# One int32 load of the adjacency in place of two casting loads, in a four-layer graph network

**Profiler page.** How to read it: one execution, slowest core, us unless ns; L and a number is a source line. 1 busy time by engine, 2 the same in 40 slices (tenths; PEclk the granted TensorE clock), 3 DMA queues, 4 the chain that set the end, 5 groups by cost and what they waited for, 6 DMA issues and landing times.

```text
span 182.0 us, 2625 instructions; the slowest of 8 cores (175.5 to 182.0 us)
## 1 busy us (share of the span) xinstructions
PE 142.8 (78%) x881; PEld 103.2 (57%) x881; DVE 131.2 (72%) x394; ACT 112.5 (62%) x235; POOL 37.2 (20%) x48
## 2 busy tenths in 40 slices
PE   7579559966990898777597658859999999999941
PEld 2238339955740665645375435536588787688830
DVE  0840896787589997999999923926788776966882
ACT  3013344699341987999989995761755776566630
POOL 6520400029730000000000023650313222022000
PEclk9955855899697557999969999985899999999997
DMA  5999996000000000000000000000000000000012
GB/s 146 208 180 205 222 303 193 4 0 0 0 0 2 2 4 0 0 0 4 0 0 4 2 5 0 0 0 5 0 0 0 0 4 0 0 0 0 0 39 77
DMA packets 5581, 7.32 MB, mean 40 GB/s; under 512 B 192, under 2 KB 3264, under 8 KB 5568
## 3 DMA queue, kind: packets, MB, share of 16 engines
q0 software_dynamic: 2112, 3.15, 8.3%
q1 hardware_dynamic: 3312, 3.74, 8.0%
q10 hardware_dynamic: 144, 0.27, 0.7%
HBM read 7.68 MB, written 0.52 MB: 45 GB/s over the span
## 4 chain that ended last, share of the span: by engine, by line
PE 41%; DVE 21%; ACT 20%; DMA 9%; issue 5%; POOL 3%; DVEq 0%; POOLq 0%; ACTq 0%
DMA adj_h<-in_adj 9%; ACT probs L404 7%; PE bank L886 6%; DVE probs L603 5%; PE bank L876 4%; PE bank L910 4%; PE bank L1000 4%; ACT pT L413 4%; PE bank L997 3%; PE bank L998 3%; DVE probs L613 3%; PE bank L898 3%; ACT hn L420 3%; PE bank L957 2%; PE bank L983 2%
## 5 line engine op out<-in xcount | busy, mean ns | idle before, releaser
L886 PE MATMUL bank<-ident,probs 128*128 128x128 f32 x160 | 28.4, 312 | 15.8 <-ACT probs L404 15.5
L886 PEld LDWEIGHTS bank<-ident,probs 128*128 128x128 f32 x160 | 20.5, 160 | 23.9 <-issue 14.2
L344 POOL TENSOR_TENSOR rstd<-var_eps,power 128x4 f32<-128x4 f32 x8 | 12.5, 1558 | 97.5 <-DVE var_eps L588 97.5
L404 ACT ACTIVATE probs<-probs,shift 128x512 f32<-128x512 f32 x40 | 28.7, 717 | 3.7 <-DVE shift L632 3.7
L613 DVE SCALAR_TENSOR_TENSOR probs<-spread,s_lift,probs 128x512 f32<-128x512 f32 x40 | 29.6, 743 | 0.0
L603 DVE CUSTOM_DVE_ANT_0 probs<-spread,mask 128x512 f32<-128x512 f32 x40 | 26.8, 685 | 2.4 <-PE bank L886 1.5
L413 ACT ACTIVATE pT<-bank 128x512 f32<-128x512 f32 x40 | 23.3, 592 | 4.7 <-PE bank L886 4.4
L876 PE MATMUL bank<-hT,dst_rep 128*128 128x512 f32 x20 | 13.3, 779 | 1.4 <-ACT hT L390 1.4
L866 PE MATMUL bank<-ident,hn 128*128 128x128 f32 x32 | 6.6, 342 | 8.1 <-DVE hn L595 4.4
L390 ACT ACTIVATE hT<-bank 128x512 f32<-128x512 f32 x8 | 4.8, 596 | 13.2 <-PE bank L866 13.2
L898 PE MATMUL bank<-values,pT 128*128 128x128 f32 x64 | 9.8, 306 | 2.0 <-DVE x L662 1.9
(11 more groups left out here) (149 smaller groups left out, 309.4 us busy)
## 6 DMA issues: line engine op xcount, KB each, us to landing
adjt_i<-in_adj_t SPq DMA_DIRECT2D x2, 1024.0 KB, 19.1
edges<-in_adj POOLq DMA_DIRECT2D x2, 1024.0 KB, 16.0
adj_h<-in_adj POOLq DMA_DIRECT2D x2, 512.0 KB, 19.8
weights_sb<-in_weights SPq DMA_DIRECT2D x1, 579.0 KB, 9.5
xin<-in_x SPq DMA_DIRECT2D x2, 256.0 KB, 4.8
out<-pT SPq DMA_DIRECT2D x2, 256.0 KB, 2.3
weights_sb<-in_weights ACTq DMA_DIRECT2D x1, 261.0 KB, 3.6
```

Of the source, the lines that this page charges most:

```text
L344: g.tensor_tensor(p.rstd[:], p.var_eps[:], power[:], op=ALU.pow).then_inc(p.rstd_ready, 1)
L404: s.activation(row, row, ACT.Exp, bias=p.shift[:, head, c:c + 1], accum_out=p.den[:, head, c:c + 1]).then_inc(p.probs_ready, 1)
L886: last = t.transpose(p.banks[unit % 2][:, j * P:(j + 1) * P], p.probs[:, unit // 4 % 2, unit % 4, j * P:(j + 1) * P], ident[:])
```

**Timings so far.**

- median of 3 runs: 183.15 us (181.37 to 184.02)
- span of the profiled execution (slowest core): 182.0 us; the eight cores 175.5 to 182.0
- TensorE busy: 142.8 us (78%)
- VectorE busy: 131.2 us (72%)
- ScalarE busy: 112.5 us (62%)
- GpSimd busy: 37.2 us (20%)
- software DMA queue / SyncE's queue: 3.15 MB / 3.74 MB
- x, from issue to landing: 4.8 us
- late weights, from issue to landing: 9.5 us
- bf16 adjacency, from issue to landing: 19.8 us
- GpSimd's relu of `hn`, 128x512 float32: 1.50 us
- GpSimd's subtraction `gates_lo`, 128x1536 float32: 3.44 us

**Computes.**

```
x = x + L0(h)   # attention, one head, adj == 0 masked
x = x + L1(h)   # attention, four heads, adj != 1 masked
x = x + L2(h)   # pairwise products, chosen by adj == 1, 2, 3, 4
x = x + L3(h)   # three rounds of a GRU over A = (adj != 0)

L0, L1:  e = leaky_relu(s1[:, None] + s2[None, :]); e = where(mask, -inf, e)
         softmax(e) @ (h W)
L2:      sigmoid(where(adj == 1, leaky(h a0 h^T), ...)) @ h + bias
L3:      m = h @ weight[i]; aggr = A^T @ m; h = gru(aggr, h)
```

**Change tried.** The two casting loads are gone. SyncE's queue loads graph 0's adjacency as int32 in four row blocks behind graph 0's x, and graph 1's in four blocks behind the late weights. The first mask is made block by block (`k0` to `k3`) from int32, the second in one piece into a tile of its own, and ScalarE's count reads the int32 tile. GpSimd has a new step `edges`: it writes 0 or 1 as fp32r over the int32 tile, block by block, once both masks and the count have read it. The tables `TURNS` of all four engines are laid out anew, and ScalarE's order in L2 is changed a little.

```diff
 VECTOR_STEPS = (
-    norm(0, ["stats0"]) + ["mask0", "m0", "m1", "m2", "m3", "src0", "top0", "u0", "below0", "u1", "max0", "u2", "u3", "den0", "rden0"]
+    norm(0, ["stats0"]) + ["k0", "k1", "m0", "k2", "m1", "k3", "m2", "m3", "src0", "top0", "u0", "below0", "u1", "max0", "u2", "u3", "den0", "rden0"]
     + ["add0", "add1"] + norm(1, ["stats1_0", "add2", "stats1_1", "add3", "stats1_2", "stats1_3"]) + ["mask1", "values1", "n0", "n1", "n2", "n3"]
     + [s for c in range(3) for s in
        [f"top{c + 1}", f"v{4 * c}", f"n{4 * c + 4}", f"below{c + 1}", f"v{4 * c + 1}", f"n{4 * c + 5}",
...
 SCALAR_STEPS = (
     rows(0) + ["dst0", "values0", "u0", "u1", "t0", "u2", "t1", "u3", "t2", "t3"] + rows(1) + ["count", "dst1", "dst2", "dst3", "dst4"]
     + [s for n in UNITS1 for s in [f"v{n}"] + [f"q{n - 1}"] * (n > 0) + [f"a{n // 4 - 1}"] * (n > 1 and n % 4 == 1)] + ["q15", "a3"]
-    + rows(2) + ["z0", "z1", "h0", "z2", "h1", "z3", "h2", "h3"]
+    + rows(2) + ["z0", "z1", "z2", "z3", "h0", "h1", "h2", "h3"]
     + ["norm3"] * (3 in NORMS_ON_SCALAR) + rounds(("split", "rows3"), "old", "agg", "hidden_n", "joint_r", "joint_z", "mix", "turn"))
 TENSOR_STEPS = (
     ["rows0", "dst0", "src0", "values0", "t0", "t1", "s0", "t2", "s1", "t3", "s2", "s3", "rows1", "dst1", "values1", "dst2", "dst3", "dst4"]
...
     + ["a3", "r3"]
     + ["rows2", "z0", "z1", "z2", "z3", "kinds", "w0", "w1", "w2", "w3"]
     + rounds(("rows3",), "agg", "hidden_r", "hidden_n", "joint_r", "joint_n", "hidden_z", "joint_z", "turn"))
-GPSIMD_STEPS = ["var0", "var1", "var2", "relu2", "var3", "g0_old", "g1_old", "g2_old"]
+GPSIMD_STEPS = ["var0", "var1", "edges", "var2", "relu2", "var3", "g0_old", "g1_old", "g2_old"]
 ENGINE_STEPS = {"vector": VECTOR_STEPS, "scalar": SCALAR_STEPS, "tensor": TENSOR_STEPS, "gpsimd": GPSIMD_STEPS}
 
 
 TURNS = {
     "vector": (
-        3, 1, 2, 2, 5, 1, 7, 4, 1, 1, 1, 1, 1, 6, 4, 1, 6, 13, 48, 3, 2, 2, 1, 11, 1, 11, 1, 2, 1,
-        7, 1, 2, 1, 2, 1, 7, 1, 3, 1, 1, 1, 1, 1, 2, 1, 1, 1, 3, 2, 2, 1, 2, 1, 1, 6, 2, 3, 2, 1,
-        5, 1, 1, 1, 4, 1, 1, 1, 1, 3, 1, 1, 2, 1, 3, 1, 1, 5, 2, 1, 4, 1, 1, 2, 1, 3, 2, 1, 4,
+        4, 3, 5, 2, 8, 1, 3, 7, 3, 3, 1, 2, 8, 3, 1, 12, 18, 2, 8, 3, 1, 2, 3, 1, 5, 5, 3, 1, 2, 2,
+        10, 2, 1, 1, 1, 4, 2, 1, 1, 3, 1, 2, 2, 6, 1, 4, 1, 2, 1, 5, 2, 10, 2, 7, 8, 2, 4, 2, 1, 6,
+        1, 4, 1, 1, 1, 1, 4, 1, 1, 5, 1, 1, 5, 2, 1, 4, 1, 1, 2, 1, 3, 5, 1, 1,
     ),
     "scalar": (
-        3, 1, 2, 1, 4, 1, 2, 6, 1, 2, 8, 1, 9, 1, 7, 1, 1, 1, 3, 1, 2, 2, 8, 2, 1, 5, 1, 4, 1, 5,
-        1, 18, 1, 1, 1, 1, 7, 1, 1, 9, 6, 3, 2, 3, 2, 2, 2, 2, 3, 3, 2, 2, 2, 2, 1, 1, 3, 5,
+        2, 1, 2, 1, 5, 1, 2, 6, 1, 2, 6, 4, 7, 3, 13, 2, 3, 4, 6, 1, 5, 3, 1, 5, 1, 14, 1, 4, 1, 3,
+        6, 1, 2, 9, 6, 3, 2, 2, 2, 3, 1, 1, 2, 1, 2, 3, 2, 2, 1, 1, 2, 2, 2, 5, 1,
     ),
     "tensor": (
-        4, 3, 2, 1, 6, 6, 1, 2, 7, 1, 5, 1, 5, 2, 1, 2, 8, 2, 1, 5, 1, 6, 1, 9, 1, 1, 1, 1, 7, 1,
-        1, 8, 1, 1, 6, 1, 1, 5, 1, 2, 3, 1, 4, 4, 1, 3, 3, 1, 2, 1, 2, 6, 1, 1,
+        3, 1, 1, 2, 1, 1, 7, 6, 1, 2, 5, 3, 2, 1, 2, 2, 9, 2, 2, 1, 3, 1, 4, 4, 1, 1, 1, 11, 1, 2,
+        1, 1, 1, 1, 4, 1, 3, 5, 1, 4, 6, 1, 1, 3, 1, 4, 3, 1, 4, 3, 1, 4, 3, 1, 2, 1, 2, 6, 1, 1,
     ),
     "gpsimd": (
-        1, 1, 1, 1, 2, 2, 2, 2, 1, 1, 1, 1,
+        1, 1, 1, 1, 3, 3, 2, 2, 1, 1, 1, 1,
     ),
 }
 
...
             p.x1 = own("x1", [P, C, D])
             p.x2 = xin
             p.x3 = by_rows(pT[:, 1, 3, :])
-            p.adj_h = own("adj_h", [P, C, N], bf16)
+            with nc.sbuf_tensor(f"adj_i_{g}", [P, C, N], i32) as adj_i:
+                p.adj_i = adj_i
+            p.edges = own("edges", [P, C, N], fp32r)
             p.adjt_i = own("adjt_i", [P, C, N], i32)
-            p.edges = own("edges", [P, C, N], fp32r)
             p.stats = own("stats", [P, C, 6])
             p.moments = own("moments", [P, C, 2])
             p.var_eps = own("var_eps", [P, C])
...
             p.minus_mean, p.lift = own("minus_mean", [P, C]), own("lift", [P, C])
             p.hn = own("hn", [P, C, D])
             p.hT = own("hT", [P, N])
-            p.mask = own("mask", [P, C, N], bf16)
+            p.mask0 = own("mask0", [P, C, N], bf16)
+            p.mask1 = own("mask1", [P, C, N], bf16)
             p.count = own("count", [P, 1])
             p.other_kinds = own("other_kinds", [P, 1], i32)
             p.cell = own("cell", [P, 1])
...
             p.state_lo = own("state_lo", [P, C, D], fp32r)
             p.out_sb = by_rows(pT[:, 1, 2, :])
             p.banks = [bank(f"bank{b}_{g}") for b in range(4)]
-            (p.x_loaded, p.adj_loaded, p.adjt_loaded, p.edges_loaded, p.stored, p.dve_step, p.var_ready,
+            (p.x_loaded, p.adj0_loaded, p.adj1_loaded, p.adj2_loaded, p.adj3_loaded, p.adjt_loaded, p.edges_ready, p.stored, p.dve_step, p.var_ready,
              p.rstd_ready, p.lift_ready, p.hn_ready, p.hT_ready, p.hT_copied, p.mask0_ready, p.max_ready, p.shift_step,
              p.shift_ready, p.logits_ready, p.probs_ready, p.dst_ready, p.dst_copied, p.src0_ready,
              p.s1_copied, p.val0_ready, p.val0_copied, p.turned, p.pT_copied, p.summed, p.av_copied,
...
         @block.sync
         def _(sp):
+            def adjacency(p):
+                for c, loaded in enumerate(p.adj_blocks):
+                    sp.dma_start(p.adj_i[:, c, :], rows(adj, p.graph)[:, c, :]).then_inc(loaded, 16)
+
             sp.dma_start(graphs[0].xin[:], rows(x, 0)).then_inc(graphs[0].x_loaded, 16)
+            adjacency(graphs[0])
             for p in graphs[1:]:
                 sp.dma_start(p.xin[:], rows(x, p.graph)).then_inc(p.x_loaded, 16)
             sp.dma_start(weights_sb[:, EARLY:], weights[:, EARLY:]).then_inc(late_loaded, 16)
+            for p in graphs[1:]:
+                adjacency(p)
             for p in graphs:
                 sp.dma_start(p.adjt_i[:], rows(adj_t, p.graph)).then_inc(p.adjt_loaded, 16)
             for p in graphs:
...
             pool.wait_ge(const_ready, 5)
             g.affine_select(out=ident[:], in_=ident[:], compare_op=ALU.not_equal, fill=1.0, base=0,
                             pattern=[[-1, P]], channel_multiplier=1).then_inc(const_ready, 1)
-            for p in graphs:
-
-                g.dma_start(p.adj_h[:], rows(adj, p.graph)).then_inc(p.adj_loaded, 16)
 
             def bias_diagonals():
                 pool.wait_ge(early_loaded, 16)
...
                     if n in NORMS_ON_SCALAR:
                         pool.wait_ge(p.rstd_ready, n + 1)
                         g.tensor_tensor(p.lift[:], p.minus_mean[:], p.rstd[:], op=ALU.mult).then_inc(p.lift_ready, 1)
-                    if n == 0:
-                        g.dma_start(p.edges[:], rows(adj, p.graph)).then_inc(p.edges_loaded, 16)
+                elif step == "edges":
+                    pool.wait_ge(p.mask0_ready, C)
+                    pool.wait_ge(p.mask1_ready, MASKS1)
+                    pool.wait_ge(p.count_ready, 1)
+                    for c in range(C):
+                        g.tensor_scalar(p.edges[:, c, :], p.adj_i[:, c, :], 0.0, 1.0, ALU.is_equal,
+                                        ALU.is_lt).then_inc(p.edges_ready, 1)
                 elif step == "relu2":
                     pool.wait_ge(p.hn_ready, 3)
                     g.tensor_scalar(p.hr[:, :, :], p.hn[:, :, :], 0.0, None, ALU.max).then_inc(p.hr_ready, 1)
...
                     s.activation(p.values[:, :, :].rearrange("p c d -> p (c d)"), p.banks[2][:, :],
                                  ACT.Copy).then_inc(p.val0_copied, 1)
                 elif step == "count":
-                    act.wait_ge(p.adj_loaded, 16)
-
-                    s.activation(p.probs[:, 1, :, :], p.adj_h[:, :, :], ACT.Abs, bias=minus_half[:, 0:1],
+                    for c in range(C):
+                        act.wait_ge(p.adj_blocks[c], 16)
+                    s.activation(p.probs[:, 1, :, :], p.adj_i[:, :, :], ACT.Abs, bias=minus_half[:, 0:1],
                                  accum_out=p.count[:, 0:1]).then_inc(p.count_ready, 1)
                 elif step[0] == "u":
                     exponents(p, n, 0, n)
...
             def masked_max(p, unit, head, c):
+                mask = p.mask1 if head else p.mask0
                 last = v.tensor_tensor_reduce(out=p.probs[:, unit // 4 % 2, unit % 4, :], in0=p.spread[:, max(head - 1, 0), :],
-                                              in1=p.mask[:, c, :], scale=1.0 / LIFT, scalar=-3e38,
+                                              in1=mask[:, c, :], scale=1.0 / LIFT, scalar=-3e38,
                                               op0=ALU.subtract, op1=ALU.max, accum_out=p.rmax[:, head, c:c + 1])
                 if unit % 4 == 3:
                     last.then_inc(p.max_ready, 1)
...
             def attention(p, step, chain):
                 n = int(step[-1])
-                if step == "mask0":
-                    dve.wait_ge(p.adj_loaded, 16)
```

(22 more changed lines are left out.)

**Forecast.** It took graph 0's first masked maximum to be bound by the adjacency load (VectorE idle 7.77 us): 183.15 - 5.9 + 0.5 + 2 + 1 = 180.75, less about 2 for closed waits: 178.8 us, range 173.5 to 184.

**Outcome.** Change in run time: -3.9%.

The changed kernel takes 176.11 us (median of 4 runs, 175.53 to 176.57) against 182.85 us before: a ratio of 0.9613, 95% interval 0.9527 to 0.9699. Some executions of a kernel show a lower granted clock on some cores and take longer, so ratios and intervals are made without them, while medians are of all executions. The profiled execution has a span of 174.1 us on its slowest core; the eight cores lie between 170.4 and 174.1 us, where before they lay between 175.5 and 182.0.

The account below looks back on a forecast made before the run.

Parts of the forecast that it names:

- The masks fall into the idle time and the maxima start at 14.3, 5.9 us earlier: Layer 0, VectorE: graph 0's four masks fill its idle wait; maxima start at about 14.3 instead of 20.15 us, 5.9 earlier.
- The late weights cost 0.5 us: Start, loads: late weights land at about 14 to 16 us, near when TensorE wants them, costing 0.5 us.
- Masks add 4 us of VectorE, 2 on the path: VectorE, both layers: graph 1's blocks and both second masks add about 1.3 us each, 4 us; 2 on the path.
- Edges are 12 us of GpSimd and delay graph 1's third variance by 1 us: GpSimd: eight edge blocks at a relu's 1.50 us make 12 us; graph 1's four precede its third variance, costing 1 us.
- At worst the edges stall VectorE by 8 us, and the time is 186.5: Layer 1, strongest way to slower: GpSimd's edges stall VectorE, some 8 us return, 186.5 us; slower by over 2% had 0.13.
- The new turns may win or lose a microsecond, and close 2 us of waits: Engine turns: may win or lose a microsecond; waits they close in layer 0 take about 2 us off the sum.

**Why the prediction was right in sum and not in all of its terms.**

The prediction gave 178.8 us with a range of 173.5 to 184 us, and faster; measured were 176.11. The main cause of the gain: VectorE no longer waits for the adjacency ahead of layer 0 (7.77 us in the slowest core before), so layer 0 runs early, and TensorE's granted clock is 0.84 to 1.00 over the eight cores from 20 to 32 us, where it was 0.61 to 0.72 in five of them. The int32 loads in the order of the change bring this only with the new turns. With the old turns they bring most of it once they are issued behind graph 1's x and the late weights, as these medians and ratios to the kernel before show:

| | old turns | new turns |
|---|---|---|
| old casting loads | 183.25 us | 181.46 us, 0.9975 |
| int32, graph 0's behind its x (the change) | 182.35 us, 1.0014 | 176.11 us, 0.9613 |
| int32, all behind both x and the late weights | 177.66 us, 0.9676 | 174.06 us, 0.9558 |

(The median of the kernel before, timed beside them, was 182.85 us beside the change, 183.34 beside the 177.66, and 183.25 beside the rest.)

That the sum came within 3 us of the measured time is partly luck: the earlier start was put 2 us too high, the clock was left out, and the new turns, on which the whole gain depends in this order of loads, stood in it as 2 us.

Where the time goes, in means over the eight cores of the profiled executions, in us from the start:

| | x of graph 0 | first maximum | graph 1's 2nd variance | graph 0's 3rd | graph 1's 3rd | span |
|---|---|---|---|---|---|---|
| before | 5.74 | 19.66 | 48.28 | 102.90 | 112.56 | 178.38 |
| int32 loads, old turns | 6.46 | 19.56 | 50.60 | 101.95 | 114.94 | 177.79 |
| casting loads, new turns | 5.50 | 19.00 | 51.36 | 101.09 | 113.09 | 177.72 |
| the change | 6.87 | 15.76 | 45.09 | 95.61 | 108.36 | 172.65 |
| int32 behind x and weights, old turns | 5.45 | 14.73 | 45.41 | 98.26 | 111.25 | 173.95 |
| int32 behind x and weights, new turns | 5.50 | 13.87 | 43.08 | 93.44 | 106.20 | 171.29 |
| before, idle stretch of TensorE filled | 5.48 | 19.01 | 45.35 | 99.26 | 108.49 | 174.24 |

(A variance is dated by the start of GpSimd's power for it, which the layer norm needs. Graph 1's second closes layer 0, the thirds close layer 1.)

Point by point:

- "The masks fall into the idle time and the maxima start at 14.3, 5.9 us earlier": the mechanism was right, the size was not. The maxima start at 14.5 to 17.3 us over the cores, 3.9 us earlier in the mean and 2.9 in the slowest core. They wait for ScalarE's copy of the logit row (`spread`), and behind it for x, which landed at 4.86 to 8.79 us with 1 MB of adjacency issued right behind it; the prediction left it at about 5. With the adjacency behind both x and the weights it landed at 4.88 to 6.25. The Trainium skill, DMA: Bandwidth & Descriptors, section Queues, rings and completion order, says that data descriptors carry no barrier and that completion is not first in, first out for one issuing engine. No row here shows one of these loads overtaking another.
- "The late weights cost 0.5 us": they cost nothing. They took 9.2 us from issue to landing in the slowest core (9.5 before). TensorE started the products with them (for the gates of the GRU) at 18.97 us there, with no idle time ahead of them in any core: later than the 15.97 of before, as x was later, and at 15.24 in the core whose x landed at 4.86. The 579 KB of weights need no place ahead of the adjacency to be in time.
- "Masks add 4 us of VectorE, 2 on the path": one int32 block took 0.42 us and the second mask 1.22 to 1.52, and VectorE's busy time rose from 131.2 to 134.3 us, by 3.1. How much of it lay on the path was not measured alone; graph 1's second variance, which closes layer 0, still comes 3.2 us earlier in the mean.
- "Edges are 12 us of GpSimd and delay graph 1's third variance by 1 us": the work was 16.6 us, as a block took 2.10 us and not the 1.50 of the relu that it was priced by, but the delay was 0.93 us (from 107.91 to 108.84 in the slowest core, 0.9 in all eight). GpSimd's turns have graph 1's blocks behind graph 0's third variance, though GpSimd was idle for 38.57 us before it.
- "At worst the edges stall VectorE by 8 us, and the time is 186.5" (178.8 and 8 are 186.8): they did not. Only graph 0's four blocks ran beside maxima; graph 1's ran at 101.24 us, when layer 1's were done. VectorE's 40 maxima went from a mean of 685 to 710 ns and its 40 logits from 743 to 767, about 2 us in all. The 3.04 us operation beside GpSimd's long subtraction is still there, at 2.78 us. The Trainium skill, GPSIMD Engine Reference, section Key points, says that GpSimd and VectorE share their SBUF interfaces, with contention for instructions of two SBUF inputs; the maxima and logits with their two tensors each, at 0.68 and up to 1.09 us beside the edges, agree.
- "The new turns may win or lose a microsecond, and close 2 us of waits": this is the step that failed most. Without them the change's loads are worth nothing measurable (182.35 us, ratio 1.0014, 0.9956 to 1.0072), because the old order takes graph 1's statistics ahead of graph 0's norm, and graph 1's x now lands behind graph 0's adjacency (14.05 us in the slowest core, 3.88 us of idle time). The prediction took the 5.9 us as the gain of the loads alone, and did not follow what the moved x of graph 1 stands in front of. With the loads behind both x and the weights, where this does not bite, the new turns are worth 3.6 us by the medians (177.66 to 174.06), about 2 by the ratios, and their intervals overlap.
- TensorE's clock was not in the sum at all, and it is a part of the gain. Before, TensorE stood idle for 3.25 us at 21 to 24 us in the slowest core, waiting for graph 1's norm, which VectorE reached late as it had waited for the adjacency. The granted clock there was 0.62 from 20 to 32 us (1.2 GHz for most of it), and four of the five cores with a clock of 0.61 to 0.72 there ended at 180.0 to 182.0 us, the other four cores at 175.5 to 175.7. Eight useless matmuls in that stretch brought the clock to 1.00 in all cores and the time to 179.76 us, from 183.25 by the medians (ratio 0.9835, 0.9735 to 0.9936). In the changed kernel that clock was 0.84 to 1.00, and 0.92 to 1.00 in both kernels with the loads behind x and weights; in the two that won nothing it was 0.50 to 0.83 (old loads, new turns) and 0.73 to 1.00 (the change's loads, old turns). The Trainium skill, TensorE: Matmul & The Clock Gate, section HAM oscillation, says that idle gaps of TensorE bring the slow clock back. The filled gap agrees; the idle time right before graph 1's transposes does not by itself sort the cores, as one with 1.14 us had 0.64 and one with 1.75 us had 1.00. By this run about 3 us (1 to 5 by the interval) of the loss before went through the clock; how the 6.7 us of the change divide between an earlier start and the clock can't be read off exactly, as the change alters both.

What stays open: which of the new turns bring the 2 to 4 us with the loads behind x and weights. In the means of the profiled executions they are 2.3 us ahead when layer 0 closes, 5.1 when layer 1 does, and 2.7 at the end; this was not taken apart. Nor is it known why an idle time of much the same length cost the clock in some cores and not in others. Whether the change would be better with the adjacency further back in the queue (174.06 against 176.11 us) is likely, but the two intervals overlap.

**What to carry to other kernels.**

Before you count a load moved to the front as a gain, name everything that moves behind it, and look in the in-order list of the engine that waits: here the adjacency came early, another graph's x came late, the list had that x first, and the gain was zero until either the list or the order of the loads was changed as well. Where a wait on one engine leaves TensorE idle, price the matmuls behind the stretch at the lower clock too; a few filler matmuls on the old kernel show what the clock costs: here about 3 us. A load needed second does not have to be issued second: it must land just in time, and behind whatever the first chain waits for.

**What the runs showed of the hardware.**

- A small load can land later for what is issued behind it on the same queue: graph 0's 256 KB of x landed at up to 8.79 and 7.74 us in the two kernels with four 256 KB blocks right behind it (mean 6.87 and 6.46), and at 6.54 at most in the five with graph 1's x and the weights there (means 5.45 to 5.74).
- GpSimd took 2.10 us in the mean for a compare of 512 int32 elements a partition to fp32r with two operations, 1.50 us for a relu of as many float32, and VectorE 0.42 us for a compare and a multiplication of 512 int32 to bf16.
- Eight 128x512 bf16 matmuls that nothing reads, put into an idle stretch of TensorE, raised the granted clock of the next 12 us from 0.61 to 0.72 in five of eight cores to 1.00 in all, and the kernel became faster (ratio 0.9835).
- The same program, on data of the same shape, ran 6.5 us apart on different cores before, and 3.7 us apart after; the granted clock of one 12 us stretch (0.61 to 0.72 against 1.00) separated the cores at 180.0 to 182.0 us from those at 175.5 to 175.7, all but one.
